# A first normalisation stage: low halves on GpSimd for every other batch, the rows written scaled, the fill in six parts

## The edit

GpSimd makes the low halves of batches 0, 2, 4, 6, 8 and 10, by `tensor_tensor`; VectorE keeps the odd batches and the last. ScalarE writes the normalised rows already multiplied by 2048: VectorE makes the scaled factors in two more small operations per batch, and the copy to the high half and the subtraction have no factor left. The fill of the sums is cut into six parts of 17 tiles (13 in the last), one behind each of GpSimd's low halves. `low_done` becomes two semaphores, one for each parity of the batch.

```diff
+        factor = [m.sb(f"factor{u}", [P, 2, BATCH], F32) for u in range(2)]
+        factors = m.sem("factors")
-        low_done = m.sem("low_done")
+        low_done = [m.sem(f"low_done{u}") for u in range(2)]
+        def low_half(eng, b):
+            n, u = size_of(b), b % 2
+            eng.wait_ge(high_done, b + 1)
+            eng.tensor_tensor(pair[u][:, 0:n, 0, :], xn[u][:, 0:n, :], pair[u][:, 0:n, 1, :],
+                              ALU.subtract).then_inc(low_done[u], 1)
...
             def _(sp):
-                    sp.wait_ge(low_done, b + 1)
+                    sp.wait_ge(low_done[b % 2], b // 2 + 1)
...
             def _(dve):
                     dve.scalar_tensor_tensor(nb, mv[:, 0:n, 0], -1.0, rs, ALU.mult, ALU.mult
-                                             ).then_inc(stats, 1)
-                def low_half(b):
-                    n, u = size_of(b), b % 2
-                    dve.wait_ge(high_done, b + 1)
-                    dve.scalar_tensor_tensor(pair[u][:, 0:n, 0, :], xn[u][:, 0:n, :], PAIR,
-                                             pair[u][:, 0:n, 1, :], ALU.mult, ALU.subtract
-                                             ).then_inc(low_done, 1)
+                                             ).then_inc(factors, 1)
+                    wait(dve, normed, b - 1)
+                    dve.tensor_scalar(factor[b % 2][:, 0, 0:n], rs, PAIR, None, ALU.mult)
+                    dve.wait_ge(factors, b + 1)
+                    dve.tensor_scalar(factor[b % 2][:, 1, 0:n], nb, PAIR, None, ALU.mult
+                                      ).then_inc(stats, 1)
...
-                    if b > 0:
-                        low_half(b - 1)
+                    if b % 2 == 0 and b > 0:
+                        low_half(dve, b - 1)
-                low_half(BATCHES - 1)
+                low_half(dve, BATCHES - 1)
...
             def _(pool):
-                pool.memset(keep["red"][:, 0:RT, :], 0.0)
                 pool.memset(keep["red"][:, RT, P + TILES:RW], 0.0)
                 pool.memset(keep["red"][:, RT + 1, D:RW], 0.0)
                 pool.wait_ge(ends_done, 1)
                 pool.partition_all_reduce(...).then_inc(reduced, 1)
+                share = -(-RT // (BATCHES // 2))
+                for b in range(0, BATCHES - 1, 2):
+                    low_half(pool, b)
+                    tiles = slice(b // 2 * share, min(RT, (b // 2 + 1) * share))
+                    pool.memset(keep["red"][:, tiles, :], 0.0)
...
             def _(act):
-                    wait(act, low_done, b - 1)
+                    if b > 1:
+                        act.wait_ge(low_done[u], b // 2)
                     for j in range(n):
-                        t = b * BATCH + j
                         ins = act.activation(xn[u][:, j, :], x[u][:, j, :], ACT.Identity,
-                                             scale=keep["rs"][:, t:t + 1], bias=keep["nb"][:, t:t + 1])
+                                             scale=factor[u][:, 0, j:j + 1], bias=factor[u][:, 1, j:j + 1])
                     ins.then_inc(normed, 1)
                     act.wait_ge(normed, b + 1)
                     wait(act, pair_out[u], 16 * (b // 2))
-                    act.activation(pair[u][:, 0:n, 1, :], xn[u][:, 0:n, :], ACT.Copy, scale=PAIR
+                    act.activation(pair[u][:, 0:n, 1, :], xn[u][:, 0:n, :], ACT.Copy
                                    ).then_inc(high_done, 1)
```

## The program it belongs to

```python
xn = _layernorm(x, axis=-1)                        # x: 12500 x 256
x = x + gnn(xn, relvectors, ..., src, dst, edge_type)   # gathers xn[src] for 200,000 edges
      + mix(xn, ...)                               # linear attention and a feed-forward part
x = x + ffn(_layernorm(x, axis=-1), ...)           # eight experts
```

## Baseline

| | before |
|---|---|
| device time, median of 3 (lowest to highest) | 4426.13 us (4420.55 to 4428.63) |
| the profiled execution's own time | 4427.02 us |
| its span in the profile | 4425.2 us |
| PE, PEld, DVE, ACT, POOL busy | 91%, 72%, 61%, 44%, 37% |
| first stage: first instruction of the second stage's body | 135.5 us |
| DVE, ACT busy from 40 to 120 us | 69.8 us, 53.5 us of 80 |
| DMA share from 40 to 120 us | 0.75 to 0.83 |

### Its profile

The page is one execution under the profiler, slowest core; times in us unless marked ns, Lnnn a source line. Parts: engine busy times, 40 slices in busy tenths (PEclk is TensorE's granted clock), DMA queues, the critical chain, the costliest instruction groups (busy, mean ns, idle before and its releaser), DMA issues. The chain is left out here.

```text
span 4425.2 us, 76184 instructions
## 1 busy us (share of the span) xinstructions
PE 4025.3 (91%) x21942; PEld 3171.2 (72%) x21943; DVE 2700.6 (61%) x6335; ACT 1961.0 (44%) x3120; POOL 1631.6 (37%) x1572
## 2 busy tenths in 40 slices
PE   0698899999999999879998969999999999999999
PEld 0355566666666666557776758888888888888888
DVE  8555455556655656557676757565656565666655
ACT  5444222222222222132222327666666666666666
POOL 2455477777777777555665500000000000000000
PEclk9999899999999999989999979999999999999999
DMA  7665344444443444345544421000000000000000
GB/s 238 210 199 189 115 129 130 128 129 129 131 131 119 130 122 124 93 146 153 153 153 129 148 80 51 13 18 20 10 20 11 20 10 20 11 20 10 20 11 17
DMA packets 249732, 407.99 MB, mean 92 GB/s; under 512 B 42456, under 2 KB 185120, under 8 KB 249504
## 3 DMA queue, kind: packets, MB, share of 16 engines
q0 software_dynamic: 75072, 205.10, 15.7%
q1 hardware_dynamic: 171584, 195.78, 13.8%
q10 hardware_dynamic: 2848, 4.19, 0.3%
HBM read 326.03 MB, written 78.91 MB: 92 GB/s over the span
## 5 line engine op out<-in xcount | busy, mean ns | idle before, releaser
L568 POOL DMA_INDIRECT mix_msg<-xn_pairs,mix_edge_b x1000 | 1030.4, 1030 | 357.7 <-issue 328.9
L2101 DVE TENSOR_TENSOR moe_act_lo<-moe_act,moe_act_hi 128x512 fp32r<-128x512 f32 (+1 forms) x800 | 539.7, 682 | 531.6 <-ACT moe_act_hi L1969 529.1
L1969 ACT ACTIVATE moe_act<-moe_ps_h,moe_shift,moe_scale 128x512 f32<-128x512 f32 (+1 forms) x800 | 618.2, 773 | 412.8 <-PE moe_ps_h L1820 371.7
L1969 ACT ACTIVATE moe_act_hi<-moe_ps_h,moe_shift,moe_scale 128x512 fp32r<-128x512 f32 (+1 forms) x800 | 611.2, 764 | 0.0
L1264 POOL DMA_INDIRECT gru_msg<-xn_pairs,gru_edge x364 | 377.7, 1038 | 302.6 <-issue 119.0
L1820 PE MATMUL moe_ps_y<-moe_w_hi,moe_act_hi 128*128 128x256 f32 x1568 | 440.8, 281 | 6.0 <-DVE moe_x L2107 3.2
L1820 PE MATMUL moe_ps_y<-moe_w_lo,moe_act_hi 128*128 128x256 f32 x1568 | 437.9, 279 | 0.0
L1820 PE MATMUL moe_ps_y<-moe_w_hi,moe_act_lo 128*128 128x256 f32 x1568 | 437.4, 279 | 0.0
L602 PE MATMUL mix_ps_seg<-mix_msg,mix_hot 128*128 128x272 f16 x1428 | 347.1, 284 | 66.5 <-DVE mix_hot L949 48.4
L2114 DVE SCALAR_TENSOR_TENSOR moe_x<-moe_ps_y,moe_gate,moe_x 128x256 f32<-128x256 f32 x784 | 325.3, 477 | 127.1 <-PE moe_ps_y L1820 127.0
L760 PE MATMUL mix_ps_pc<-mix_w,mix_h 128*128 128x256 f32 x1600 | 358.0, 379 | 0.5 <-issue 0.3
(11 more groups left out here) (244 smaller groups left out, 7875.0 us busy)
## 6 DMA issues: line engine op xcount, KB each, us to landing
mix_msg<-xn_pairs,mix_edge_b POOLq DMA_INDIRECT x1000
xn_turned<-mix_xT SPq DMA_DIRECT2D x26, 512.0 KB, 3.7
mix_xT<-xn_turned SPq DMA_DIRECT2D x26, 512.0 KB
mix_xn<-xn_rows SPq DMA_DIRECT2D x25, 512.0 KB, 4.4
gru_xT<-xn_turned SPq DMA_DIRECT2D x25, 512.0 KB, 3.7
gru_raw<-in_x SPq DMA_DIRECT2D x25, 512.0 KB, 4.4
gru_raw<-mid_rows SPq DMA_DIRECT2D x25, 512.0 KB, 5.6
all_rows<-gru_raw SPq DMA_DIRECT2D x25, 512.0 KB, 3.2
```

Source lines behind the costliest of these rows:

```text
L568: pool.indirect_dma_start(msg[c.ring][:, k, 0:2 * D], None, d["pairs"], bass.IndirectOffsetOnAxis(edge[c.u][:, c.q, 0, k:k + 1], 0)).then_ ...
L1969: ins = act.activation(t[:, b, 0:tiles * P], p_h[l][b][:, 0:tiles * P], ACT.Relu, scale=scale[:, l, c:c + 1], bias=shift[:, l, c:c + 1])
L2101: dve.tensor_tensor(act_lo[l][e % 2][:, b, 0:tiles * P], act_f[l][:, b, 0:tiles * P], act_hi[l][e % 2][:, b, 0:tiles * P].bitcast(F32), AL ...
```

## Timing with the edit

Slower: a run takes 0.88% more time than it did.

| | before | after |
|---|---|---|
| device time, median (lowest to highest) | 4425.41 us (4420.55 to 4428.63) | 4464.18 us (4460.04 to 4468.02) |
| ratio, 95% interval | | 1.0088 [1.0071, 1.0106] |
| the profiled execution's own time, its span | 4427.02, 4425.2 us | 4468.02, 4466.2 us |
| first instruction of the second stage's body on VectorE | 135.48 us | 164.36 us |

The change makes the kernel 38.8 us slower. The prediction had the direction, not the size: 4443 us, with 4462 as the upper end.

A forecast was written before the change was run, and what follows sets the result against it. It took the first stage as bound by VectorE held at the start, then by VectorE and the loop of loading, statistics and scaling at 8.80 us a batch. Sum: +20 less 3, some 4443 us, range 4416 to 4462.

The forecast's parts named there:

- GpSimd's long fill holds VectorE at the start: Start of the first stage: GpSimd's 22.31 us fill holds VectorE's eight-column operation; the change takes off about 8.7 us.
- Pairs of batches are lengthened by the hold: First stage's batch loop: held small operations make a pair 18.4 to 23.4 us against 17.6, about 4 lost in each of five.
- The price of GpSimd's subtraction: GpSimd's low halves in the first stage: 2,048 elements bounded by 1.7 us at fill speed, 5.1 with three streams.
- The start gains 3 us net: First stage up to batch 2: much of the 8.7 us comes back through reduction, low half 0, store and load; 3 gained.
- The first stage's change carries straight to the end: Stages behind the first: everything waits for its end near 136 us, so its change passes to the kernel's time unaltered.
- The way in which it might have ended faster: First stage: small operations slip past GpSimd's shorter instructions, the start's 8.7 us stay, 4416 us; chance of faster 0.22.

## Afterwards

### Why the prediction was right in direction and too small

The main cause of the 38.8 us is that VectorE's eight-column operations, which make the factors that ScalarE waits for, are held by GpSimd: 20.3 of the 38.8 us come from four pairs of batches in which this happens. In the changed kernel one of them takes up to 7.4 us instead of 0.17 in each second batch, until GpSimd's subtraction (4.05 us) and the fill behind it (3.95 us) are over. With the low halves back on VectorE the hold was 3.6 us and pairs of batches came every 20.7 us; with the fill back at the start it was 3.2 us and they came every 18.6; with both as changed it is 7.2 us and 22.5; with only the scaled rows there is no hold and they came every 17.3, against 17.1 before.

Point by point:

- **GpSimd's long fill holds VectorE at the start, and the change takes that off.** Right: the operation that ends the first statistics starts 8.6 us earlier (16.50 against 25.12 us).
- **Pairs of batches are lengthened by the hold.** Right in mechanism, somewhat small in size. The prediction had about 4 us in each of five pairs, 20 in all; its own bounds left 0.8 to 5.8 a pair, and it gave no reason for 4. Measured from batch 3 to batch 11, four pairs took 89.1 us against 68.8: 5.1 a pair, 20.3 in all, where the prediction had 16. The fifth pair ends at batch 3 and is counted with the start below, so that 20 for five pairs meets 20.3 for four is luck. The 2.28 us that each second batch saves on VectorE is inside that.
- **The price of GpSimd's subtraction, bounded between 1.7 and 5.1 us.** Right: it measures 4.05 us. The Trainium skill, GPSIMD Engine Reference, gives 4497 ns in its section Elementwise side-by-side cycle accounting; the trace is 10% below it, with one float16 input and a float16 output.
- **The start gains 3 us net.** Here the first mis-sized term lies. With this gain and the first of its five pairs the prediction is 1 us behind at batch 3. Taken at the operation that ends a batch's statistics, at batch 2 the changed kernel is 7.6 us ahead (34.81 against 42.42 us), at batch 3 it is 8.6 us behind (59.84 against 51.21). The prediction named the chain (reduction, low half 0, store, load) but let it take back only 5.7 of the start's 8.7 us. GpSimd was not ready for 9.3 us from the start of the reduction, 6.67 of them a gap with no instruction shown; the load of batch 3 was issued at 42.69 us, VectorE waited 14.17 us for it, and the first hold (2.7 us) came on top. With the reduction moved behind the last fill, low half 0 started at 23.7 instead of 38.2 us, the first stage ended 5.5 us earlier and the kernel took 33.0 us more than before instead of 38.8. Even so batch 3 was 3.2 us behind (54.38 against 51.21), now with a hold of 7.96 us ahead of it: so the order of GpSimd's queue is only a part of the lost start, and as far as the traces show the holds are the rest.
- **The first stage's change carries straight to the end.** Here the second lies. The first stage ends 28.9 us later, the kernel takes 38.8 us more. In the profile the third stage grows from 790 to 799 us, at a granted clock of 0.93 instead of 0.94, and TensorE is busy there for 8.2 us more with the same work. The difference comes in steps of 1.4 to 1.9 us where the records show TensorE at 1.2 GHz, and not at 2.4, for longer in one kernel than in the other. A later end of the first stage does not do that by itself: the kernel before with a start that ended 23.3 us later took 23.7 us more. Nor does one part of the change: the scaled rows alone and the fills alone left 1.8 and 1.7 us behind the first stage. The four kernels that combine parts (the change itself, and the change with the low halves back on VectorE, with the fill back at the start, or with the reduction moved) left 8.6 to 13.6. Mean granted clocks go the same way (0.980 in those four, 0.981 in the others and in the kernel before). What in the combination moves the clock is not settled: no run here shows it.

So the sum was -3 + 20 = +17. Split at batch 3 and at the end of the first stage it was +1 + 16 + 0, and the chip gave +8.6 + 20.3 + 9.9 = +38.8. The way in which it might have ended faster (the small operations slip past GpSimd's shorter instructions) did not happen in any kernel: even fills of 3.95 us held them, the fill in six parts alone made the kernel 9.4 us slower in spite of its better start, and two GpSimd instructions back to back held one operation as if they were one.

With the reduction moved, a subtraction of GpSimd held a two-input operation of VectorE for 3.99 us, and the fill right behind it let the next two-input operations through at 0.17 us but held a tensor_scalar for 3.17. The Trainium skill, SBUF — State Buffer, section Who interferes with whom, says that a `tensor_scalar` of VectorE can need the port pair that it shares with GpSimd, that an operation with two SBUF inputs collides only with a GpSimd instruction that reads SBUF, and that whoever issues first keeps the port pair for its whole instruction while "the other fully blocks". The traces agree, with GpSimd the first to issue in each case shown.

### What to carry to other kernels

Moving work to GpSimd was not free for VectorE here, even though it took work off VectorE: look at which of VectorE's operations run at the same time and what waits for them. A tiny operation at the head of another engine's chain waited for the end of GpSimd's instruction, and of the one behind it too where GpSimd went on at once; so one long fill ahead of the loop (a single hold of 8.7 us) was cheaper here than six short ones in it. And when a producer moves to another engine, follow its first instance through every queue that orders behind it: here a store that waited for GpSimd kept back a load that had nothing to do with it.

### What the runs showed of the hardware

- GpSimd showed a gap of 6.05 to 6.67 us with no instruction when its queue went from a reduction over the partitions to a subtraction (6.67 and 6.66 us), and also when it went from subtractions and fills to the reduction (6.05). From a reduction to a fill there was none in the two kernels without a subtraction on GpSimd: the fill started as the reduction ended. The subtraction showed no gap where no reduction had run before it, and the reduction none where no subtraction had. The reduction's own record was 2.61 to 2.62 us in the three kernels that subtract on GpSimd and 4.55 in the five that do not. The Trainium skill, GPSIMD Engine Reference, section Instruction dispatch, has the first call to a freshly loaded kernel pay a code load of about 6 us with no instruction in the profile. The gap fits that in size, but no run here shows a load, and what the gap is stays open.
- A tensor_scalar of VectorE that waited was not let in between a subtraction and a fill of GpSimd whose records overlap by 0.06 us: the hold was 7.2 us over both. Where a semaphore wait stood between two fills, the waiting operation got in between, and the next one was then held for 22.34 us.
- A held operation counts as busy in the profile: the eight-column tensor_scalar that is held showed 31.8 us over 12 instructions in the first stage, against 10.7 before, and 0.17 us each where nothing held it.
- GpSimd filled 26,656 columns in 22.31 us and 4,624 in 3.95, 0.84 to 0.85 ns a column of float32; its subtraction of 2,048 columns took 4.05 us, VectorE's 2.29.
